# First loads split over two queues, and GpSimd's subtractions cut into half blocks and moved in time, in a block of products that stands on TensorE

## What was changed

Three things are changed. The first four blocks of x (256 KB each) are issued from ScalarE's queue instead of between the weight blocks in SyncE's. The four `y_sum` subtractions of an image, each over 128 x 1024 elements, become eight over 128 x 512; each waits only for its own half, and ScalarE's waits for them count the halves. For image 0, the four sums into R12 may start after 9 instead of 12 low parts, and the four sums into RT after them wait until 24 low parts of the weight sums are done.

```diff
             for k in range(KB):
                 sp.dma_start(a11_raw[:, k, :], wpg_v[:, k, 0, :]).then_inc(a_first[k], 16)
-                sp.dma_start(flat_t[:, 4 * R11 + k, :], x_v[0, :, k, 0:HALF]).then_inc(b_first[k], 16)
...
                     else:
-                        act.wait_ge(y_summed, 4 * b + {1: 2, 3: 3, 4: 1, 5: 4}[j])
+                        act.wait_ge(y_summed, 8 * b + {1: 2, 3: 4, 4: 0, 5: 6}[j] + k + 1)
...
+            for k in range(KB):
+                act.dma_start(flat_t[:, 4 * R11 + k, :], x_v[0, :, k, 0:HALF]).then_inc(b_first[k], 16)
             for k in range(KB):
                 act.wait_ge(a_first[k], 16)
...
             def b_sums(b):
                 if isinstance(b, int):
-                    pool.wait_ge(b_lo_ready, KB * 3)
+                    pool.wait_ge(b_lo_ready, KB * 2 + 1)
...
                     b_sum(R12, R22, R12, k, ALU.subtract)
+                if isinstance(b, int):
+                    pool.wait_ge(a_lo_ready, KB * A_ORDER.index(4) + KB)
                 for k in range(KB):
...
-            def y_sum(dst, in0, in1):
-                nc.gpsimd.tensor_tensor(dst, in0, in1, ALU.subtract).then_inc(y_summed, 1)
+            def y_sum(dst, in0, in1, k):
+                nc.gpsimd.tensor_tensor(dst[:, k, :], in0[:, k, :], in1[:, k, :], ALU.subtract).then_inc(y_summed, 1)
 
             def y_sums(b, odd):
 
-                pool.wait_ge(w_ready, SET * (2 * b + 1) + 2)
-                pool.wait_ge(y_lo_ready, KZ * STAGES * b + KZ)
-                y_sum(Y11[odd], Y12, Y11[odd])
-                pool.wait_ge(w_ready, SET * (2 * b + 2))
-                pool.wait_ge(y_summed, 4 * b + 1)
-                y_sum(YT, Y22, Y11[odd])
-                pool.wait_ge(y_summed, 4 * b + 2)
-                y_sum(Y12, Y22, Y12)
-                pool.wait_ge(y_lo_ready, KZ * (STAGES * b + z_order(b).index(1) + 1))
-                y_sum(YT, Y21[odd], YT)
+                for k in range(KZ):
+                    pool.wait_ge(w_ready, SET * (2 * b + 1) + k + 1)
+                    pool.wait_ge(y_lo_ready, KZ * STAGES * b + k + 1)
+                    y_sum(Y11[odd], Y12, Y11[odd], k)
+                for k in range(KZ):
+                    pool.wait_ge(w_ready, SET * (2 * b + 1) + KZ + k + 1)
+                    pool.wait_ge(y_summed, 8 * b + k + 1)
+                    y_sum(YT, Y22, Y11[odd], k)
+                for k in range(KZ):
+                    pool.wait_ge(y_summed, 8 * b + k + 1)
+                    y_sum(Y12, Y22, Y12, k)
+                for k in range(KZ):
+                    pool.wait_ge(y_lo_ready, KZ * (STAGES * b + z_order(b).index(1)) + k + 1)
+                    y_sum(YT, Y21[odd], YT, k)
```

## The program it belongs to

```python
# x: (16, 1024, 32, 32) f32; Wt, Wp, Wg: (512, 1024); Wz: (1024, 512)
t = einsum('oc,bchw->bohw', Wt, x)
p = einsum('oc,bchw->bohw', Wp, x)
g = einsum('oc,bchw->bohw', Wg, x)
# per image b, over n = (c, h, w):  att[k] = sum_n a_k * p^k * g,  k = 0..2
y = sum_k att[k] * a_k * t^k
z = einsum('oc,bchw->bohw', Wz, y)
zn = (z - mean(z)) * rsqrt(var(z) + 1e-5)      # over one image
out = zn * gn_w + gn_b + x
```

## Baseline

| what | value |
|---|---|
| device time, median of 3 | 2624.86 us (2623.23 to 2625.84) |
| profiled execution, own time | 2623.92 us |
| its span in the trace | 2622.0 us |
| TensorE busy | 2553.6 us (97%) |
| VectorE busy | 1939.8 us (74%) |
| ScalarE busy | 877.4 us (33%) |
| GpSimd busy | 603.1 us (23%) |
| mean granted TensorE clock | 0.995 |

### One profiled run, no edit

How to read it: one execution, slowest core, us unless ns; L and a number is a source line. 1 busy time by engine, 2 the same in 40 slices (tenths; PEclk the granted TensorE clock), 3 DMA queues, 4 the chain that set the end, 5 groups by cost and what they waited for, 6 DMA issues and landing times.

```text
span 2622.0 us, 34240 instructions
## 1 busy us (share of the span) xinstructions
PE 2553.6 (97%) x11202; PEld 2097.6 (80%) x11202; DVE 1939.8 (74%) x2807; ACT 877.4 (33%) x1295; POOL 603.1 (23%) x392
## 2 busy tenths in 40 slices
PE   7999999999999999999999999999999999999995
PEld 5888888888888888888888788887888878788884
DVE  8776667777666777766778777877778667777777
ACT  4222222222222222223433433344333433344333
POOL 2332234333223334321101111011101111011102
PEclk9999999999999999999999999999999999999998
DMA  4111111111111111112324543355334543345334
GB/s 161 49 49 65 65 48 64 48 48 48 64 64 48 64 48 48 48 64 88 115 102 145 193 154 131 118 177 181 125 129 146 193 147 132 125 177 178 128 145 161
DMA packets 111386, 280.57 MB, mean 107 GB/s; under 512 B 7840, under 2 KB 7840, under 8 KB 111264
## 3 DMA queue, kind: packets, MB, share of 16 engines
q1 hardware_dynamic: 93984, 216.04, 24.7%
q10 hardware_dynamic: 17280, 62.92, 6.1%
HBM read 211.82 MB, written 67.11 MB: 106 GB/s over the span
## 4 chain that ended last, share of the span: by engine, by line
PE 81%; DVE 10%; issue 4%; ACT 3%; ACTq 0%; DMA 0%; POOL 0%; DVEq 0%; SPq 0%; POOLq 0%
PE bank_a L361 14%; PE bank_a L363 14%; PE bank_a L362 14%; PE bank_b L361 13%; PE bank_b L363 13%; PE bank_b L362 13%; DVE x_lo L919 2%; DVE stats L969 2%; DVE flat_t L811 1%; ACT x_hi L615 1%; DVE split_b L793 1%; DVE z_sb L958 1%; DVE fin L1018 1%; ACT fin L675 1%; ACT y_hi L655 0%
## 5 line engine op out<-in xcount | busy, mean ns | idle before, releaser
L793 DVE TENSOR_TENSOR split_b<-flat_t,split_b 128x512 fp32r<-128x512 f32 x448 | 405.3, 912 | 336.9 <-ACT split_b L539 336.9
L1196 POOL TENSOR_TENSOR flat_t<-flat_t 128x512 f32<-128x512 f32 x248 | 405.4, 1656 | 783.8 <-DVE split_b L793 760.3
L539 ACT CAST split_b<-flat_t 128x512 fp32r<-128x512 f32 x448 | 279.8, 625 | 876.3 <-PE bank_a L363 430.8
L361 PE MATMUL bank_a<-split_b,split_a 128*128 128x512 f32 x768 | 301.3, 392 | 10.2 <-DVE split_b L793 6.9
L361 PE MATMUL bank_b<-split_b,split_a 128*128 128x512 f32 x768 | 300.4, 391 | 5.2 <-DVE split_a L780 3.5
L362 PE MATMUL bank_a<-split_b,split_a 128*128 128x512 f32 x768 | 300.4, 391 | 0.0
L363 PE MATMUL bank_a<-split_b,split_a 128*128 128x512 f32 x768 | 300.2, 391 | 0.0
L362 PE MATMUL bank_b<-split_b,split_a 128*128 128x512 f32 x768 | 298.9, 389 | 0.0
L363 PE MATMUL bank_b<-split_b,split_a 128*128 128x512 f32 x768 | 298.9, 389 | 0.0
L919 DVE TENSOR_TENSOR x_lo<-x_raw,x_hi 128x1024 fp32r<-128x1024 f32 x128 | 216.7, 1693 | 92.3 <-ACT x_hi L615 92.2
L1222 POOL TENSOR_TENSOR y_raw<-y_raw 128x1024 f32<-128x1024 f32 x64 | 167.9, 2623 | 365.9 <-DVE y_raw L927 268.6
(11 more groups left out here) (121 smaller groups left out, 4899.7 us busy)
## 6 DMA issues: line engine op xcount, KB each, us to landing
x_raw<-in_x_dram SPq DMA_DIRECT2D x132, 512.0 KB, 3.7
flat_t<-in_x_dram SPq DMA_DIRECT2D x61, 1024.0 KB, 4.9
fin<-in_x_dram SPq DMA_DIRECT2D x120, 512.0 KB, 5.2
out_dram<-fin ACTq DMA_DIRECT2D x116, 512.0 KB, 3.5
flat_t<-in_x_dram SPq DMA_DIRECT2D x4, 512.0 KB, 9.4
flat_t<-in_wpg_t_dram SPq DMA_DIRECT2D x4, 512.0 KB, 10.2
z_sb<-in_wt_t_dram SPq DMA_DIRECT2D x4, 512.0 KB, 5.2
z_sb<-in_wz_t_dram SPq DMA_DIRECT2D x4, 512.0 KB, 6.6
```

What stands on the lines that cost most here:

```text
L361: nc.tensor.matmul(bank, hi_w, hi_x, start=first, stop=False, skip_group_check=resumed)
L539: nc.scalar.copy(b_hi[:, k, :], flat_t[:, 4 * B_FROM[j] + k, :]).then_inc(b_hi_ready, 1)
L793: nc.vector.tensor_tensor(b_lo[:, k, :], flat_t[:, 4 * B_FROM[j] + k, :], b_hi[:, k, :].bitcast(FP32), ALU.subtract).then_inc(b_lo_ready, 1)
L1196: nc.gpsimd.tensor_tensor(d, i0, i1, op).then_inc(b_summed, 1)
```

## Measured

The kernel now needs 0.96% less time.

The changed kernel takes 2598.96 us (median of 4, 2598.19 to 2599.38) against 2624.05 us for the kernel before in the same runs: a ratio of 0.9904 (95% interval 0.9886 to 0.9921), faster by 25.1 us. The forecast was 2605 us, with a range of 2596 to 2615 us.

What follows compares the result with a forecast made beforehand. The prediction took TensorE, busy 97% of the span, as the bound, so only its idle time could be won. It summed 17 us from phase 2 and 3 us from image 0 to 20 us, giving 2605 us, range 2596 to 2615 us.

Steps and rivals of the forecast that it cites:

- x_lo stands until GpSimd's instruction is done, so half an instruction is half a stand: Phase 2: VectorE's x_lo, 3.38 us beside a 2.40 us sum, waits behind one half at most, ending about 1.2 us earlier.
- GpSimd may keep its turn for both halves (the rival at 2614 us): Phase 2: only the sums' earlier start is left, about 0.6 us an image, about 2614 us; no chance of its own given.
- eight sums may hold up more low parts than before (the rival at 2635 us): Sums delay more low parts, some 0.7 us an image, nothing won in image 0: 2635 us; slower given 4%.
- 1.0 to 1.3 us an image, 17 us in phase 2: Phase 2: TensorE's waits for x_lo shrink in each of 15 images, 15 to 19 us gained, 17 in the sum.
- almost one for one: Both phases: each microsecond of TensorE idle time removed shortens the kernel by nearly as much, since work runs back to back.
- image 0 gives 1 to 4 us (3 us in the sum): Image 0: holding back the second group of sums frees four weight splits, but sums fall beside later subtractions; 1 to 4 us.
- the first loads move TensorE's first matmul by less than 1 us either way: Kernel start: the first matmul, at 5.58 us, moves by less than 1 us, since the same bytes must come.

## Looking back

### Why the prediction was right, and where its sizes were off

**The main cause.** In phase 2 of the kernel before, TensorE waited 18.8 us in 14 pieces, one in each of 14 images, for a VectorE subtraction, x_lo, that stood beside GpSimd's last y sum of the image; with the sums in halves none of these waits is left. With the halves alone the kernel took 2599.8 us against 2622.6 us, 22.9 us, where the whole change gained 25.1 us. The forecast, 20 us gained, fell 5 us short, and its term for phase 2 is the one that was too small.

**Step: x_lo stands until GpSimd's instruction is done, so half an instruction is half a stand.** Right. Beside the whole sum x_lo took 3.38 us, beside halves 2.05 us, alone 1.22 us; the difference to 1.22 us is 2.16 us (nearly all of a whole sum of 2.40 us that had started 0.1 us earlier) and 0.83 us (the rest of one half). The Trainium skill, page "SBUF — State Buffer", section "SBUF: two separate sides", says that VectorE and GpSimd contend for one pair of ports, as an exclusive lock held for a whole instruction, where, among other cases, VectorE reads two operands from SBUF and GpSimd reads SBUF too. The trace agrees: x_lo and the scaled output row, both with two such operands, were held up to the end of a sum, while the multiplications of u by t, which read one operand from PSUM, took 2.70 or 2.71 us for four in the kernel before, with a GpSimd sum beside them and without.

**Step: GpSimd may keep its turn for both halves (the rival at 2614 us).** It did not. The two halves together ran from 1718.12 to 1722.02 us, and x_lo was done at 1720.88 us, before the second. (The rival's own terms, 15 times 0.6 us, give 2616 us alone and 2613 us with the 3 us of image 0; its 2614 us is neither.)

**Step: eight sums may hold up more low parts than before (the rival at 2635 us).** They did hold up the two y_lo behind x_lo (2.37 us for both, not 1.28 us), but TensorE's waits for y_lo fell, from 2.3 us to 0.9 us.

**Step: 1.0 to 1.3 us an image, 17 us in phase 2.** The mechanism was right, the term mis-sized: the halves alone gained 22.9 us, and in the traces of before and after the whole change phase 2 is 22.0 us shorter. Three things were off. The prediction counted 15 images, but the first of its 15 waits (0.96 us) has no sum beside it and stayed; this one error made the term too large. It let x_lo end about 1.2 us earlier; in the image shown x_lo got 1.33 us shorter and its cast came 0.48 us earlier besides, 1.8 us in all, where the wait there was 1.30 us, so the wait is gone entirely. And it priced a microsecond of TensorE's idle time "almost one for one", but a wait costs more than its recorded idle time. One wait, from the run with only the first three sums in halves:

```profile
1728.96 0.39 PE L363 MATMUL bank_a<-x_hi,w_lo 128*128 128x512 f32 x1
1730.28 0.50 PE L361 MATMUL bank_a<-x_hi,w_hi 128*128 128x512 f32 x1 [0.93 <-DVE x_lo L919]
1730.61 0.39 PE L362 MATMUL bank_a<-x_lo,w_hi 128*128 128x512 f32 x1
```

In the steady row the matmuls start 0.227 us apart, each recorded with 0.39 us, so that the records overlap. Over the wait they start 1.32 us apart, 1.09 us more than the steady step, where 0.93 us are recorded as idle; the next starts 0.33 us later, another 0.1 us. Matmul by matmul, the starts at the waits for x_lo and at the seven matmuls after each account for 22.1 us between before and after, where the recorded idle time fell by 18.8 us. The rest of phase 2 changed by little, some down and some up (for y_lo in the last image 1.4 us less, for z_sb there 1.0 us more).

The prediction had named both sources of the saving, the last sum and the sums ahead of it, and their sizes came out near: with only the last sum in halves 18.3 us were gained (1.2 us an image), with only the first three 6.3 us (0.4 us an image, 0.6 forecast).

**Is it the shorter instruction or the earlier start?** Both. With short sums that start no earlier than the whole ones did, 11.8 us were gained of the 22.9 us, about half; of the 18.8 us of waits 12.8 us went, about two thirds. (Part of the difference is TensorE's clock in image 0, which fell for longer in that trace; see the last section.) There x_lo of the last block fell to 2.28 us as it should, but the six halves ahead took 9.63 us instead of 8.22 us for three whole sums, presumably because VectorE got in between more often, and the last of them then held up the scaled output row (2.31 us, not 1.27 us). ScalarE casts the next block only after that row, so this part won nothing. With a wait for each half the sums start about 0.7 us sooner after VectorE's first product (0.86 us against 1.53 us), and ScalarE's cast of the last block follows the cast before it by 7.14 us, not 7.62 us.

**Step: image 0 gives 1 to 4 us (3 us in the sum).** Within its range as far as the runs show: with that part alone the kernel took 2620.4 us against 2622.5 us, a ratio of 0.9992 (0.9982 to 1.0002), which the timing does not resolve; in the trace the fifth product starts 0.8 us earlier (62.37 against 63.21 us) and no slow matmuls follow it (six follow the new wait before the fourth). The prediction expected the second group of sums to fall beside later subtractions. They did, and no wait of TensorE in the list falls there; the first group cost it, by slowing the subtractions from 36 us on and opening a new wait of 2.6 us. With the whole change TensorE's clock fell once there as it had before: before, after a wait of 3.17 us, eight matmuls took about 0.63 us instead of 0.39 us; after, eight such matmuls follow the wait of 2.56 us. The mean granted clock from 45 to 70 us is 0.93 in both.

**Step: the first loads move TensorE's first matmul by less than 1 us either way.** Wrong, at no cost to the time: it moved by 1.7 us, from 5.58 to 7.31 us. ScalarE now issues the four loads first, 1.88 us, and its table load of 1.28 us, which used to start at 0.72 us, starts at 2.63 us. But the first cast waited 1.30 us longer than that, for the first weight block, and started at 5.22 us instead of 3.47 us. So the block, which landed later, set the start, and not the table load; why it landed later was not tested (the x blocks are now issued beside the weight blocks, both from 0.73 us on). The next product does not start from there: it waits for the weight sums, whose blocks landed 0.3 us earlier, and TensorE's waits for them fell from 3.5 us in four to 1.4 us in two with the whole change. With the loads alone the fifth product started 0.2 us earlier, and the total of 2620.9 us against 2622.5 us (0.9994, interval 0.9984 to 1.0004) resolves no effect. The Trainium skill, page "DMA: Bandwidth & Descriptors", section "Issuing engines are not separate DMA queues", says that a second issuing engine saves only the issuing time; the later blocks agree with that, landing a few tenths of a microsecond sooner and no more. That the first weight block came later is not in it.

### What to carry to other kernels

Where TensorE waits for a VectorE subtraction that takes two or three times its usual time, look for the GpSimd instruction beside it: here its length was what VectorE stood for, and cutting it in two took most of the stand away (2.16 us fell to 0.83 us) even though GpSimd's own busy time grew (603 to 641 us). Cut the waits with the instruction, half by half: the same short instructions with the old, whole waits gained 11.8 us where 22.9 us were to be had. Price a wait of TensorE by the distance between the starts of its matmuls, not by the recorded idle time (22.1 us against 18.8 us here). Loads put ahead of the first activation in ScalarE's queue pushed its table load back by their issue time (from 0.72 to 2.63 us), though the first weight block came later still.

### What the runs showed that was not expected

Shorter instructions beside another engine's can take longer in sum and shift the stand to another operation: six halves with the old waits took 9.63 us where three whole sums took 8.22 us.

TensorE's clock blurs small differences. In six of the traces TensorE waits 3.2 us before the fifth product of image 0. After that same wait the matmuls that took about 0.63 us, not 0.39 us, were eight in the kernel before, none with the halves alone, 13 with the halves and old waits, none with the last sum halved, 14 with the first three halved, and eight with the loads alone; the mean granted clock from 45 to 70 us was 0.93, 1.00, 0.86, 1.00, 0.86 and 0.93. Such matmuls start 0.43 us apart and not 0.227 us, so each costs 0.2 us, up to 2.8 us in all. The edits of the y sums do not reach that place, so a difference of 1 to 3 us between two single traces need not be the change's. What decides how long the clock stays down there stays open.

And the turns are not always even. In image 0 of the kernel before, GpSimd became ready at 39.16 us, when VectorE had just begun a row of eight subtractions without idle time between them:

```profile
39.00 2.49 DVE L785 TENSOR_TENSOR sums_b<-flat_t,sums_b 128x512 f32<-128x512 f32 x4
39.16 7.14 POOL L1196 TENSOR_TENSOR flat_t<-flat_t 128x512 f32<-128x512 f32 x2 [38.04 <-DVE split_b L793]
...
41.41 2.49 DVE L780 TENSOR_TENSOR split_a<-sums_a,split_a 128x512 fp32r<-128x512 f32 x4
```

All eight ran at their full speed, 0.6 us each, and GpSimd's first two sums took 7.14 us. The same kind of subtraction from 51.84 us on, four `split_a` in a row beside later sums, took turns with GpSimd (5.78 us for the four). With the sums begun at 35.6 us instead, as in the run with image 0 alone, the two engines took turns too (1.79 us for a VectorE operation, and 6.79 us for four sums). Why VectorE lets GpSimd in there and not in the row of eight was not tried.
